# Two transfers, of 112 and of 13 rows, in place of each transfer of 125 rows

### What is the reference?

```python
x = x + gnn0(layernorm(x), src, dst)       # two SAGE layers: relu(h @ W_self0 + mean @ W_neigh0 + b0), then the second
x = x + ffn0(layernorm(x))                 # x @ W, W unfolded from tensor-train factors
x = x + gnn1(layernorm(x), src, dst)       # attention over edges:
#   h = x @ W;  e = exp(-leaky_relu(al[src] + ar[dst]));  out = elu(segment_sum(e * h[dst], src) / rowsum)
x = x + ffn1(layernorm(x))                 # mixture of 8 experts, the best 2 of each node
```

### What does the change do?

Each transfer whose rows are the 125 partitions of a tile becomes two transfers, of rows 0 to 111 and of rows 112 to 124, issued one after the other on the same queue. Both add 16 to the same semaphore, so waits count in steps of 32 in place of 16. It covers loads and stores of node tiles (500.0 KB each) and of count tiles (610.4 KB each), 160 transfers in all. The transfers of 128 rows (xt, weights, gathers) stay as they are. In the diff below the other places, which are of the same two kinds, are left out.

```diff
+LANDED = 32
+
+
+def move_rows(eng, to, rows, landed):
+
+    for part in (slice(0, 112), slice(112, P)):
+        eng.dma_start(to[part], rows[part]).then_inc(landed, 16)
+
+
 def load_counts(eng, counts, counts_by_src, done, t):
 
-    eng.dma_start(counts[:, :, :].bitcast(F32),
-                  counts_by_src[bass.ds(t, 1), :, :, :].rearrange("o s k d -> (o s) k d")).then_inc(done, 16)
+    move_rows(eng, counts[:, :, :].bitcast(F32), counts_by_src[bass.ds(t, 1), :, :, :].rearrange("o s k d -> (o s) k d"), done)
...
     def store(self, sp, t):
         sp.wait_ge(self.y_ready, 2 * t + 2)
-        sp.dma_start(node_rows(self.out, t), self.d.y[:, :]).then_inc(self.y_stored, 16)
+        move_rows(sp, node_rows(self.out, t), self.d.y[:, :], self.y_stored)
...
             if j == 0:
                 dve.wait_ge(self.own_ready, 2 * t + 2)
-                dve.wait_ge(self.y_stored, 16 * t)
+                dve.wait_ge(self.y_stored, LANDED * t)
...
             def store_by_dst(t):
                 sp.wait_ge(by_dst_ready, 3 * t + 3)
-                sp.dma_start(counts_by_dst[:, :, bass.ds(t, 1), :].rearrange("t d o s -> d (t o) s"),
-                             by_dst[:, :].rearrange("d (t s) -> d t s", s=P)).then_inc(dst_stored, 16)
+                move_rows(sp, counts_by_dst[:, :, bass.ds(t, 1), :].rearrange("t d o s -> d (t o) s"),
+                          by_dst[:, :].rearrange("d (t s) -> d t s", s=P), dst_stored)
...
             def finish(t, u, q):
                 store_token(t, u)
                 sp.wait_ge(base_ready, t + 1)
-                sp.dma_start(node_rows(base, t), x[u][:, :]).then_inc(base_stored[u], 16)
+                move_rows(sp, node_rows(base, t), x[u][:, :], base_stored[u])
                 if not fixed(t) or t + 2 < T:
-                    sp.wait_ge(base_stored[u], 16 * q + 16)
+                    sp.wait_ge(base_stored[u], LANDED * q + LANDED)
                     load_x(t + 2, u)
```

More of the change, by code:

```diff
@@ L190, in out_stored @@
     def out_stored(self, eng, t):
-        eng.wait_ge(self.y_stored, 16 * (t + 1))
+        eng.wait_ge(self.y_stored, LANDED * (t + 1))
     def banks_free(self, eng, u):
@@ L233, in loads_of @@
                     sp.wait_ge(self.before.unfold_stored, 64 * (H // 128))
-                sp.dma_start(d.x_own[:, :], node_rows(self.residual, t)).then_inc(self.x_loaded, 16)
+                move_rows(sp, d.x_own[:, :], node_rows(self.residual, t), self.x_loaded)
         store = lambda t: self.store(sp, t)
@@ L264, in tile @@
                     if j == 0:
-                        pool.wait_ge(self.x_loaded, 16 * t + 16)
+                        pool.wait_ge(self.x_loaded, LANDED * t + LANDED)
                         pool.tensor_tensor(d.x_own[:, :], d.x_own[:, :], d.bias_row[:, :], ALU.add).then_inc(self.x_biased, 1)
@@ L350, in neighbours @@
         def neighbours(t, u, first, pair=None):
-            pe.wait_ge(self.counts_loaded[u], 16 * (t // 2 if pair is None else pair) + 16)
+            pe.wait_ge(self.counts_loaded[u], LANDED * (t // 2 if pair is None else pair) + LANDED)
             ahead = first and u == 0 and self.before is not None
@@ L468, in out_stored @@
         u, pair = (t % 2, t // 2) if isinstance(t, int) else t
-        eng.wait_ge(self.y_stored[u], 16 * pair + 16)
+        eng.wait_ge(self.y_stored[u], LANDED * pair + LANDED)
     def banks_free(self, eng, u):
@@ L494, in load @@
                 self.before.out_stored(sp, (u, pair))
-        sp.dma_start(self.d.x[u][:, :], node_rows(self.rows, t)).then_inc(self.x_loaded[u], 16)
+        move_rows(sp, self.d.x[u][:, :], node_rows(self.rows, t), self.x_loaded[u])
     def store_xt(self, sp, t, u):
@@ L545, in bias_of @@
         if self.result == "residual":
-            pool.wait_ge(self.x_loaded[u], pair * 16 + 16)
+            pool.wait_ge(self.x_loaded[u], pair * LANDED + LANDED)
             if not (isinstance(pair, int) and pair == 0):
@@ L567, in gpsimd @@
             if self.after is not None:
-                pool.wait_ge(self.before.y_stored, 16 * T)
+                pool.wait_ge(self.before.y_stored, LANDED * T)
                 pool.dma_start(self.d.att_row[:, :, :].rearrange("p c n -> p (c n)"),
@@ L659, in store_y @@
             act.wait_ge(self.y_ready, 2 * t + 2)
-            act.dma_start(node_rows(self.out, t), self.d.ffn_y[u][:, :]).then_inc(self.y_stored[u], 16)
+            move_rows(act, node_rows(self.out, t), self.d.ffn_y[u][:, :], self.y_stored[u])
     def scalar(self, act):
@@ L676, in scalar @@
             for u in range(2):
-                act.wait_ge(self.before.y_stored[u], 16 * (T // 2))
+                act.wait_ge(self.before.y_stored[u], LANDED * (T // 2))
         self.result_high(act, 0, 0)
@@ L694, in stats_of @@
         d = self.d
-        dve.wait_ge(self.x_loaded[u], 16 * (pair + 1))
+        dve.wait_ge(self.x_loaded[u], LANDED * (pair + 1))
         if not self.normalize:
@@ L740, in result_of @@
                     dve.wait_ge(self.biased_ready, t + 1)
-                    dve.wait_ge(self.y_stored[u], 16 * pair)
+                    dve.wait_ge(self.y_stored[u], LANDED * pair)
                 dve.tensor_tensor(d.ffn_y[u][:, cols], d.own[u][j][0:P, :], d.biased[u][:, cols], ALU.add).then_inc(self.y_ready, 1)
@@ L794, in turn @@
         else:
-            pe.wait_ge(self.x_loaded[u], 16 * (pair + 1))
+            pe.wait_ge(self.x_loaded[u], LANDED * (pair + 1))
         if isinstance(t, int) and t == 0:
@@ L1066, in load_x @@
             def load_x(t, u):
-                sp.dma_start(x[u][:, :], node_rows(rows, t)).then_inc(x_loaded[u], 16)
+                move_rows(sp, x[u][:, :], node_rows(rows, t), x_loaded[u])
             def store_by_src(t, u, q):
                 sp.wait_ge(by_src_ready, parts_done(u, q))
-                sp.dma_start(counts_by_src[bass.ds(t, 1), :, :, :].rearrange("o s k d -> (o s) k d"),
-                             by_src[u][:, :, :].bitcast(F32)).then_inc(src_stored[u], 16)
+                move_rows(sp, counts_by_src[bass.ds(t, 1), :, :, :].rearrange("o s k d -> (o s) k d"),
+                          by_src[u][:, :, :].bitcast(F32), src_stored[u])
             def store_by_dst(t):
                 sp.wait_ge(by_dst_ready, 3 * t + 3)
-                sp.dma_start(counts_by_dst[:, :, bass.ds(t, 1), :].rearrange("t d o s -> d (t o) s"),
-                             by_dst[:, :].rearrange("d (t s) -> d t s", s=P)).then_inc(dst_stored, 16)
+                move_rows(sp, counts_by_dst[:, :, bass.ds(t, 1), :].rearrange("t d o s -> d (t o) s"),
+                          by_dst[:, :].rearrange("d (t s) -> d t s", s=P), dst_stored)
             def step(t, u, q):
@@ L1089, in step @@
                 if fixed(t) and t == T - 1:
-                    sp.wait_ge(src_stored[0], 16 * (T // 2 - 1))
+                    sp.wait_ge(src_stored[0], LANDED * (T // 2 - 1))
                     load_counts(sp, *counts_ahead, 0)
@@ L1154, in evict @@
                     if (v, n) in ((0, 0), (2, 1)) and not (fixed(q) and q == 0):
-                        act.wait_ge(src_stored[u], 16 * q)
+                        act.wait_ge(src_stored[u], LANDED * q)
                         act.wait_ge(round_ready, 6 * q - (3 if u == 0 else 0))
@@ L1166, in round_of @@
                 if r == 0 and not (fixed(t) and t == 0):
-                    act.wait_ge(dst_stored, 16 * t)
+                    act.wait_ge(dst_stored, LANDED * t)
                 if r == 0 and not (fixed(t) and t < 2):
@@ L1242, in stats_of @@
             def stats_of(t, u, q):
-                dve.wait_ge(x_loaded[u], 16 * (q + 1))
+                dve.wait_ge(x_loaded[u], LANDED * (q + 1))
                 for j in range(2):
@@ L1524, in stored_counts @@
         for u in range(2):
-            eng.wait_ge(src_stored[u], 16 * (T // 2))
-        eng.wait_ge(dst_stored, 16 * T)
+            eng.wait_ge(src_stored[u], LANDED * (T // 2))
+        eng.wait_ge(dst_stored, LANDED * T)
     return stored_rows, stored_counts
@@ L1641, in load_counts @@
             def load_counts(t, u):
-                sp.dma_start(counts[u][:, :, :], counts_by_dst[bass.ds(t, 1), :, :, :].rearrange("o d k s -> (o d) k s")).then_inc(counts_loaded[u], 16)
+                move_rows(sp, counts[u][:, :, :], counts_by_dst[bass.ds(t, 1), :, :, :].rearrange("o d k s -> (o d) k s"), counts_loaded[u])
             def load_x(t, u):
-                sp.dma_start(x[u][:, :], node_rows(rows, t)).then_inc(x_loaded[u], 16)
+                move_rows(sp, x[u][:, :], node_rows(rows, t), x_loaded[u])
             def store_token(t, u):
                 sp.wait_ge(token_ready, t + 1)
-                sp.dma_start(node_rows(tokens, t), token[u][:, :]).then_inc(token_stored[u], 16)
+                move_rows(sp, node_rows(tokens, t), token[u][:, :], token_stored[u])
             def step(t, u, q):
@@ L1674, in _ @@
             for u in range(2):
-                sp.wait_ge(token_stored[u], 16 * (T // 2))
```

(9 more changed lines are left out.)

### Where does the old version spend its time?

One profiled execution on the slowest core, in us unless ns is written; L12 is line 12 of the kernel. 1 busy time (PEld: TensorE's weight loads), 2 busy tenths in 40 slices (PEclk: granted clock), 3 DMA queues, 4 the chain that ended last, 5 costly groups with the idle time before them and its releaser, 6 DMA issues. The chain is left out here.

```text
span 1739.0 us, 24878 instructions
## 1 busy us (share of the span) xinstructions
PE 1533.0 (88%) x7515; PEld 1278.8 (74%) x7516; DVE 673.6 (39%) x1335; ACT 434.3 (25%) x675; POOL 427.5 (25%) x532
## 2 busy tenths in 40 slices
PE   4988893899999999999999999599981599979996
PEld 3556563677778877777788788599871599979995
DVE  6766652000032240000643665465446333453411
ACT  2122222000021120000200311245542144544421
POOL 1000000111105863222322000234223133332322
PEclk9888897899999999999999999799985699989998
DMA  4233336232346455333532310222223466686334
GB/s 162 66 118 124 128 107 234 104 107 106 124 147 228 153 181 171 139 130 125 179 128 85 120 39 21 93 82 108 108 104 120 148 172 182 185 271 167 77 73 83
DMA packets 62799, 226.05 MB, mean 130 GB/s; under 512 B 17273, under 2 KB 18125, under 8 KB 60575
## 3 DMA queue, kind: packets, MB, share of 16 engines
q1 hardware_dynamic: 44744, 159.43, 26.0%
q0 software_dynamic: 9856, 35.66, 8.6%
q10 hardware_dynamic: 8148, 30.29, 5.4%
HBM read 148.40 MB, written 76.97 MB: 130 GB/s over the span
## 5 line engine op out<-in xcount | busy, mean ns | idle before, releaser
L810 PE MATMUL dense_own<-wh,dense_xt 128*125 128x512 f32 x480 | 192.6, 401 | 0.1
L811 PE MATMUL dense_own<-wl,dense_xt 128*125 128x512 f32 x480 | 190.0, 396 | 0.0
L812 PE MATMUL dense_own<-wh,dense_xt 128*125 128x512 f32 x480 | 189.8, 395 | 0.0
L329 DVE TENSOR_TENSOR dense_y<-dense_own,dense_mean 125x512 f32<-125x512 f32 x40 | 25.8, 686 | 360.2 <-PE dense_own L372 335.0
L370 PE MATMUL dense_own<-wh,dense_xt 128*125 128x512 f32 x320 | 128.8, 402 | 25.7 <-DMA dense_xt<-xt 25.7
L372 PE MATMUL dense_own<-wh,dense_xt 128*125 128x512 f32 x320 | 127.7, 399 | 0.0
L371 PE MATMUL dense_own<-wl,dense_xt 128*125 128x512 f32 x320 | 127.5, 399 | 0.0
L1905 PE MATMUL att_acc<-gh,att_ph 125*125 125x342 f32 x300 | 99.8, 333 | 14.0 <-DVE att_pl L1842 14.0
L294 ACT ACTIVATE dense_mean<-dense_agg,const_dinv 125x512 f32<-125x512 f32 x36 | 22.8, 685 | 335.0 <-PE dense_agg L364 299.7
L812 PEld LDWEIGHTS dense_own<-wh,dense_xt 128*125 128x125 f32 x480 | 89.2, 186 | 23.0
L810 PEld LDWEIGHTS dense_own<-wh,dense_xt 128*125 128x125 f32 x480 | 89.2, 186 | 22.5 <-DVE dense_xt L730 0.5
(11 more groups left out here) (317 smaller groups left out, 3449.9 us busy)
## 6 DMA issues: line engine op xcount, KB each, us to landing
dense_xt<-xt SPq DMA_DIRECT2D x20, 1000.0 KB, 5.2
expert_up_raw<-in_gate_up_t SPq DMA_DIRECT2D x16, 1056.0 KB, 5.1
xt<-neigh_xt SPq DMA_DIRECT2D x10, 1000.0 KB, 11.3
xt<-dense_xt SPq DMA_DIRECT2D x10, 1000.0 KB, 9.3
dense_x<-x SPq DMA_DIRECT2D x20, 500.0 KB
const_raw<-in_w_self ACTq DMA_DIRECT2D x16, 512.0 KB, 5.5
expert_down_raw<-in_down_t SPq DMA_DIRECT2D x16, 512.0 KB, 11.5
counts_by_src<-neigh_by_src SPq DMA_DIRECT2D x10, 610.4 KB
```

The costliest lines, as they stand in the source:

```text
L810: pe.matmul(d.own[u][j][0:P, :], d.xt[u][:, 0, k, :], d.wh[:, k, cols], start=k == 0, stop=False)
L811: pe.matmul(d.own[u][j][0:P, :], d.xt[u][:, 0, k, :], d.wl[:, k, cols], start=False, stop=False)
L812: return pe.matmul(d.own[u][j][0:P, :], d.xt[u][:, 1, k, :], d.wh[:, k, cols], start=False, stop=k == K - 1)
```

### How fast was the old version?

| what | value |
|---|---|
| time, median of 3 runs | 1737.94 us (1734.68 to 1739.13) |
| profiled execution, its own time | 1740.78 us |
| its span in the profile | 1739.0 us |
| TensorE (PE) busy | 1533.0 us, 88% |
| VectorE (DVE) busy | 673.6 us, 39% |
| ScalarE (ACT) busy | 434.3 us, 25% |
| GpSimd (POOL) busy | 427.5 us, 25% |
| bytes moved, mean rate | 226.05 MB, 130 GB/s |
| queue of SyncE (q1) | 159.43 MB, 26.0% of 16 engines |
| mean granted clock of TensorE | 0.932 of full speed |

### Faster or slower?

Faster: a run takes 4.0% less time than it did.

| | before | after |
|---|---|---|
| median | 1736.31 us (1733.74 to 1739.13, 4 runs) | 1666.35 us (1665.03 to 1669.78, 4 runs) |
| ratio, 95% interval | 1 | 0.960 (0.9577 to 0.9623) |
| span in the profile | 1739.0 us | 1668.1 us |
| TensorE busy | 1533.0 us | 1517.8 us |
| TensorE idle (span less busy) | 206.0 us | 150.3 us |

The kernel is 70 us faster, more than the range allowed. Of the 70.9 us of span, 55.7 us are idle time of TensorE and 15.2 us are busy time of TensorE, whose mean granted clock rose from 0.932 to 0.948; no run tells how much of the busy time the clock alone gave back.

A forecast was written before the change was run, and what follows sets the result against it. TensorE was taken to bound the kernel, busy 1533.0 of 1739.0 us, with gains only at seams between stages. Terms of 17, 7, 4, 6 and about 4 us made 38 us, giving 1700 us, between 1678 and 1730.

The forecast's parts named there:

- the mechanism that the prediction named: Split transfers: 125 rows seem to use five engines of sixteen; both parts spread out, taking under half a transfer's time.
- The step that failed: Whole kernel: TensorE, busy 1533.0 us, never waits inside long dense stages, so gains come only at seams, 38 us together.
- The count stage: TensorE's waits behind by_dst buffers: 7 of 9.4 us gained; first loads and the first counts tile: about 4 us together.
- The end of the count stage: Counts load issue held 18.30 us behind undrained stores, then dense_own waits for xt: about 17 us come back.
- The tiles of attention: Inside attention, between its start and its last store: no term in the sum, so no gain was claimed.
- The dense stages: TensorE never waits inside them; gains only at seams, first loads and the first counts tile giving about 4 us together.
- The wait of 14.0 us ahead of attention's first product: TensorE's wait ahead of the first attention product: 4 of its 14.0 us gained.
- The end of attention: Last store issued at 1302.36, logits leave at 1311.82; at three times the rate about 6 us less, in full.
- The price of about 160 more issues: Across the queues: 0.26 us per added issue, about 42 us, spread over queues that mostly wait.

### Why was the prediction wrong in size?

The main cause of the 70 us is how the rows of a transfer are dealt to the DMA engines: a transfer of 125 rows kept about five of the sixteen busy, as a share of 0.32 reads, and parts of 112 and 13 rows nearly all of them. The last stores of attention went from a share of 0.32 and 120 GB/s to 0.93 and 291 GB/s. That was the mechanism that the prediction named, and the runs show it. With the cut moved to row 115, and the number of transfers unchanged, the share was 0.32 again and the time 1724.24 us against 1738.31 us of the kernel before it; with the cut at row 120 the share was 0.92 and the time 1669.19 us against 1744.81 us.

The Trainium skill, page "DMA: Bandwidth & Descriptors", section "Why a DMA increments its semaphore by 16 and not by 1", states that a transfer gets the largest number of engines up to 16 that divides the slowest dimension of both its sides. By that rule 125 and 115 rows get five, 120 get fifteen and 112 get sixteen; the shares of 0.32, 0.32, 0.92 and 0.93 agree with it. No run here shows how 13, 10 or 5 rows are dealt out.

The size was wrong: 38 us were forecast and 70 us came. Term by term:

- The step that failed: the prediction took TensorE's 1533.0 us of work as fixed and its idle time as lying in a few long waits at the seams between stages, and so gave the tiles of attention nothing and the other stages too little. TensorE's idle time fell by 55.7 us, 19.5 us of it at the end of the count stage and much of the rest in short waits for VectorE and ScalarE that had transfers behind them; and its busy time fell by 15.2 us, to 1517.8 us.
- The count stage was given 7 of the 9.4 us in which TensorE waits behind the counts by destination, and the first counts tile shared 4 us with the first loads of the stages. That wait gave 2.4 us, but the stage gained 25.1 us up to its last store. From the first store of counts by destination to the last, TensorE's idle time fell by 15.4 us and its busy time by 6.4 us. Its waits for rows that VectorE writes went from 12.5 to 2.1 us, and those of 5.4 us for ScalarE's copies of counts went away. Behind them stood transfers: in four of the ten tiles ScalarE waited 7.4 to 7.6 us until a store of counts had landed, and VectorE up to 3.6 us until a node tile had. With the ten stores by destination alone split the kernel was 23 us faster, with the whole count stage 34 us.
- The end of the count stage was given 17 us for the counts load whose issue was held for 18.30 us. From the last store of counts to the first dense store it gained 18.2 us: right.
- The tiles of attention were given nothing. They gained 9.9 us, because four of them took 18.0 to 20.3 us, about what 2.16 MB need at 120 GB/s (18.0 us), where a tile takes about 16.7 us once the transfers are fast. VectorE's waits for x, 30.0 us in all, pointed there, though not to the size. With attention alone split the kernel was 13 us faster.
- The dense stages were given only a part of those 4 us. They gained 18.0 us, half of it idle time of TensorE (15.9 us before, 6.8 us after) and half busy time. It came at the changes from one stage to the next: between the first store of h at 324.82 us and the first load of attention at 1097.81 us the lead over the kernel before stays at 44.8 to 44.9 us over seven stores of h and at 50.5 us over six later stores of x, and steps up at the ends of the stages. That no tile inside these stages gains was right; the size at their seams was not. With them alone split the kernel was 23 us faster.
- The wait of 14.0 us ahead of attention's first product was given 4 us and stayed at 14.0 us: what ends it is VectorE, which waits for ScalarE and GpSimd there and in no row for a transfer.
- The end of attention was given 6 us and gave 2.4 us. ScalarE writes the last logits at 1309.16 in the kernel before, 2.7 us ahead of their store at 1311.82; once the stores land early, the store of the logits waits for the logits. ScalarE's last write before:

```profile
1309.16 0.18 ACT L1762 ACTIVATE att_logit_rows<-att_turned 125x8 f32<-125x8 f32 x1 [3.62 <-PE att_turned L1921]
```

and after, 0.26 us ahead of the store at 1238.24:

```profile
1237.98 0.18 ACT L1770 ACTIVATE att_logit_rows<-att_turned 125x8 f32<-125x8 f32 x1 [3.62 <-PE att_turned L1929]
```

- The price of about 160 more issues, 42 us by the prediction and left out of its sum, was right to be left out: a pair takes 0.76 to 2.04 us on the queue, where one took about 0.27 us in most places, and of TensorE's waits none rose by more than 1.0 us; the one new entry, 2.2 us ahead of the first product with counts, stands where 3.2 us for these counts stood before.

### What carries over to other kernels?

Look at the DMA share of a stretch in which one kind of transfer runs alone: a share that stays near a third under load, as 0.32 here, can mean that the rows are dealt to few engines, and then another cut of the rows is worth trying before another order. When a shared queue gets faster, do not stop at the bottleneck engine's waits that name a transfer, nor at its longest ones. Add up its short waits too, stage by stage, and follow each from the engine that ends it to what that engine waited for. The waits of the feeding engines tell where to look and not how much comes back: of VectorE's 30.0 us for x in attention, 20.2 us turned into a wait for ScalarE. And compare the bytes of one tile at the measured rate with the time of one tile. A seam with two things to wait for gives back only as far as the second, as the end of attention did.

### What did the runs show of the hardware?

TensorE's busy time became 15.2 us shorter although none of its work was changed. In the count stage before, TensorE stood nearly still from 148 to 151 us (0.12 us busy), and its granted clock was then 0.50, the lower of its two levels, 1.2 GHz, for the next six us and most of three more. Behind the stop stood a transfer: VectorE waited 2.58 us for a node tile, and TensorE 3.98 us for VectorE.

```profile
148.54 1.29 DVE L1245 BATCH_NORM_STATS2 neigh_stats<-neigh_x 125x6 f32<-125x512 f32 x2 [2.58 <-DMA neigh_x<-in_x]
...
152.09 2.48 PE L1440 MATMUL neigh_counted<-neigh_hot_row,neigh_hot_column 128*125 x4 [3.98 <-DVE neigh_hot_row L1285]
```

By stretch, before:

```profile
148.00:151.00 3.00, 0.12 (x1) 0.00 (x0) 1.49 (x4) 0.00 (x0) 0.77 (x3) 0.78 0.38 84
151.00:154.00 3.00, 1.90 (x4) 0.64 (x4) 2.10 (x9) 0.00 (x0) 0.32 (x2) 0.50 0.49 122
154.00:157.00 3.00, 2.85 (x6) 0.90 (x6) 2.82 (x11) 0.00 (x0) 0.00 (x0) 0.50 0.90 304
157.00:160.00 3.00, 3.00 (x9) 2.34 (x8) 2.48 (x9) 0.60 (x1) 0.00 (x0) 0.51 0.34 134
```

and the same place in the kernel after, where the clock is below full speed for two stretches of mean 0.84 and 0.59 only:

```profile
138.00:141.00 3.00, 2.20 (x8) 0.73 (x6) 2.08 (x8) 0.65 (x2) 0.49 (x3) 1.00 0.77 197
141.00:144.00 3.00, 2.14 (x5) 0.79 (x6) 2.76 (x10) 0.00 (x0) 0.00 (x0) 0.84 1.06 319
144.00:147.00 3.00, 3.00 (x10) 2.27 (x10) 1.81 (x6) 0.59 (x1) 0.00 (x0) 0.59 0.98 349
```

The same product of 128x512 numbers took 0.40 us at 143.67, at a clock of 1.00, and 0.63 us at 157.66, at 0.51. So in this trace a short stop for a transfer cost twice, once as idle time and once in slower products behind it; how much of the 15.2 us this makes was not measured apart. Also, an issue of a transfer can itself be held: 18.30 us behind the stores of counts before, 12.41 us with these stores single and the load behind them split, 1.39 us with all of them split.
